# A four-layer transformer block chain: quantised FFN by token, layer norm shared out, and work moved across phase boundaries

### Which function is being tuned?

```python
def _layernorm(x, axis=-1, eps=1e-05):
    m = jnp.mean(x, axis=axis, keepdims=True)
    v = jnp.var(x, axis=axis, keepdims=True)
    return (x - m) / jnp.sqrt(v + eps)
...
def _mx_dequant(t):                      # the quantised FFN: blocks of 32 features of one token
    blocks = t.reshape(rows, feat // 32, 32)
    max_abs = jnp.max(jnp.abs(blocks), axis=-1)
    scales = jnp.maximum(max_abs / 448.0, 1e-30)
    q = (blocks / scales[..., None]).astype(jnp.float8_e4m3fn).astype(jnp.float32)
    return (q * scales[..., None]).reshape(rows, feat)

def _mx_linear(x2d, w):
    return _mx_dequant(x2d) @ _mx_dequant(w).T
...
gate = _mx_linear(x2d, gate_w); up = _mx_linear(x2d, up_w)
out = _mx_linear(jax.nn.silu(gate) * up, down_w)
...
x = x + attention(_layernorm(x), ...)     # and
x = x + ffn(_layernorm(x), ...)           # four times
```

### Which lines change?

1. Quantised FFN. The normalised input is quantised while tokens are on partitions, before it is turned back, and the turned-back copy is split. Its first products are made by token (the activations are the stationary side, 256 columns of gate and up weights the moving one), so a chunk's result has hidden units along the free axis and is quantised without a VectorE transpose. TensorE then transposes the rounded chunk, and high part and remainder are taken from PSUM. There are two sets of quantiser buffers. The remainder of the down weights moves from GpSimd to VectorE.
2. Layer norm. Of four tiles of a half VectorE normalises two, ScalarE the other two (scale and shift).
3. Boundaries. The transposes and statistics of half 0 for an FFN after rope are issued inside rope, before the last projection and the last residual addition. ScalarE runs one-element Sqrt and Silu activations ahead of need. The rope weights are loaded during the FFN before, and their high part and their remainder (one GpSimd operation) are taken near that FFN's beginning, not at its end.

```diff
+        def quant_blocks(dve, step, src, ta, tb, s):
+            n = src.shape[-1] // 32
+            am, sc, rc = s[:, 0, 0:n], s[:, 1, 0:n], s[:, 2, 0:n]
+            step(dve.tensor_reduce(am, src.rearrange("p (n c) -> p n c", c=32), AX_X, ALU.max,
+                                   apply_absolute_value=True))
+            step(dve.tensor_scalar(sc, am, 1.0 / 448.0, 1e-30, ALU.mult, ALU.max))
+            step(dve.reciprocal(rc, sc))
+            blocks, over = scaled(ta, s[:, 2])
+            step(dve.tensor_tensor(blocks, src.rearrange("p (n c) -> p n c", c=32), over, ALU.mult))
+            step(dve.tensor_scalar(tb.bitcast(I32), ta.bitcast(I32), 0x7F800000, None, ALU.bitwise_and))
+            return dve.tensor_scalar(tb, tb, 2.0 ** -6, FP8_ROUND, ALU.max, ALU.mult)
...
@@ SyncE: rope_moves, ffn_loads
+            def rope_weights(p):
+                if p < len(PHASES) and PHASES[p][0] == "rope":
+                    sp.wait_ge(x_out, 2 * (p - 1))
+                    sp.dma_start(rw_raw, rope_w[PHASES[p][1]]).then_inc(rw_in, 16)
...
                 for c in range(2):
                     w_load(c, c, True)
+                rope_weights(p + 1)
...
@@ GpSimd
             def rope(a, p):
                 if a > 0:
-                    pool.wait_ge(rw_hi, a + 2)
-                    pool.tensor_tensor(rw_lo_t, rw_raw, f32(rw_hi_t), ALU.subtract).then_inc(rw_lo, 1)
-                if a > 0:
...
+                def next_rope_lo():
+                    if p + 1 < len(PHASES) and PHASES[p + 1][0] == "rope":
+                        pool.wait_ge(rw_hi, PHASES[p + 1][1] + 2)
+                        pool.tensor_tensor(rw_lo_t, rw_raw, f32(rw_hi_t), ALU.subtract).then_inc(rw_lo, 1)
...
                     quant_round(pool, chain(pool, h_2), *hq_tmp[0], qs[:, 0]).then_inc(h_rd, 1)
+                    next_rope_lo()
                     for c in range(n):
                         if c + 1 < n:
                             split(c + 1, (c + 1) % 2, slice(0, 2 * D), w13_hi, w13_lo)
                         rounded(c, 0)
                         rounded(c, 1)
-                        split(c, c % 2, slice(2 * D, FW), w2_hi, w2_lo)
...
                 for c in range(peeled(fi)):
                     chunk(c, c % 2, c // 2, False, weighed(fi, c))
+                next_rope_lo()
@@ ScalarE
+            def normed(p, u):
+                act.wait_ge(ln_sh, 2 * p + u + 1)
+                for t in range(2, NT):
+                    j = NT * u + t
+                    i = act.activation(h_tok[:, j, :], PS[:, 4 + 2 * u + t // 2, (t % 2) * D:(t % 2) * D + D],
+                                       ACT.Identity, bias=shift[:, j:j + 1], scale=rstd[:, j:j + 1])
+                i.then_inc(ln_h2, 1)
...
                 if mx:
+                    next_rope_hi(p)
                     for c in range(n):
                         silu(c, 0)
+                        silu(c, 1)
                         if c:
                             g_split(c - 1, 0, c == 1)
-                        silu(c, 1)
                         if c + 1 < n:
                             w13_split(c + 1, (c + 1) % 2, 0, c == 0)
                         if c:
                             g_split(c - 1, 1, c == 1)
                         w2_split(c, c % 2, 0, c < 2)
-                    next_rope_hi(p)
+                    act.activation(exp_seed[:], col[:, 6:7], ACT.Sqrt)
                     g_split(n - 1, 0, False)
                     g_split(n - 1, 1, False)
...
@@ TensorE
                 out_turn(n0 + 15)
+                ln_forward(p + 1, [0])
                 pe.wait_ge(a_hi, 16 * (a + 1))
                 pe.wait_ge(a_lo, 16 * (a + 1))
                 for m in range(KC):
                     project(1, m)
...
+                def ab_tok(c, u):
...
+                    for j in range(NT):
+                        at = slice(u * H + j * P, u * H + j * P + P)
+                        mm = product(pe, PS[:, 4 + 2 * u + j // 2, j % 2 * D:j % 2 * D + D],
+                                     [(h_hi_t[:, k, at], h_lo_t[:, k, at], w_both(w_hi_t, s, k), w_both(w_lo_t, s, k))
+                                      for k in range(KC)])
+                    mm.then_inc(ab, 1)
+                def g_turn(c, u):
+                    pe.wait_ge(qg_r, 2 * c + u + 1)
...
+                    for j in range(NT):
+                        tr = pe.transpose(PS[:, 4 + 2 * u, j * P:j * P + P],
+                                          q_sets[c % 2][0][:, u, j * P:j * P + P], ident[:])
+                    tr.then_inc(g_q, 1)
...
+                for c in range(n + 1):
+                    if c < n:
+                        for u in range(2):
+                            ab_tok(c, u)
+                    for u in range(2):
+                        if c >= 1:
+                            g_turn(c - 1, u)
+                        if c >= 2:
+                            down(c - 2, u)
+                for u in range(2):
+                    down(n - 1, u)
@@ VectorE: layernorm, the chunks
-                    for t in range(NT):
+                    dve.scalar_tensor_tensor(shift[:, NT * u + 2:NT * u + NT], mv[:, NT * u + 2:NT * u + NT, 0], -1.0,
+                                             rstd[:, NT * u + 2:NT * u + NT], ALU.mult, ALU.mult).then_inc(ln_sh, 1)
+                    for t in range(2):
                         j = NT * u + t
                         s = dve.tensor_scalar(h_tok[:, j, :],
...
                 if mx:
                     for c in range(n):
-                        gate(c, 0, True)
+                        gate_tok(c, 0)
+                        quant_tok(c, 0)
+                        gate_tok(c, 1)
                         if c:
-                            quant_end(c - 1, 1)
                             g_rest(c - 1, 0)
-                        gate(c, 1, True)
-                        quant_end(c, 0)
+                        quant_tok(c, 1)
                         if c:
                             g_rest(c - 1, 1)
-                    quant_end(n - 1, 1)
+                        w2_rest(c)
```

More of the change, by code:

```diff
@@ L185, in build @@
         hq_tmp = [(tmp_a, tmp_b), tuple(q.rearrange("p u t -> p (u t)") for q in (qg_a, qg_b))]
-        h_q_t = [cw_t[:, u, :].rearrange("p (k t) -> p k t", k=KC) for u in range(2)]
+        q_sets = [tuple(q.rearrange("p (u t) -> p u t", u=2) for q in (tmp_a, tmp_b)), (qg_a, qg_b)]
         r = carve(AR)
@@ L220, in build @@
         x_out = sem("x_out")
-        ln_xT, ln_st, ln_mv, ln_sd, ln_rs, ln_h, ln_hT = (
-            sem(n) for n in ("ln_xT", "ln_st", "ln_mv", "ln_sd", "ln_rs", "ln_h", "ln_hT"))
+        ln_xT, ln_st, ln_mv, ln_sd, ln_rs, ln_sh, ln_h, ln_h2, ln_hT = (
+            sem(n) for n in ("ln_xT", "ln_st", "ln_mv", "ln_sd", "ln_rs", "ln_sh", "ln_h", "ln_h2", "ln_hT"))
         h_fr, h_2, h_rd = sem("h_fr"), sem("h_2"), sem("h_rd")
-        h_f32, h_q, h_hi, h_lo = sem("h_f32"), sem("h_q"), sem("h_hi"), sem("h_lo")
+        h_q, h_hi, h_lo = sem("h_q"), sem("h_hi"), sem("h_lo")
         rw_in, rw_in0, rw_hi, rw_lo = sem("rw_in"), sem("rw_in0"), sem("rw_hi"), sem("rw_lo")
@@ L563, in rounded @@
                     m = 2 * c + u
+                    ta, tb = q_sets[c % 2]
                     pool.wait_ge(qg_f, m + 1)
-                    quant_round(pool, chain(pool, qg_2, 2 * m), qg_a[:, u, :], qg_b[:, u, :],
-                                qs[:, u]).then_inc(qg_r, 1)
+                    quant_round(pool, chain(pool, qg_2, 2 * m), ta[:, u, :], tb[:, u, :],
+                                qs_by[:, 2 * (c % 2) + u]).then_inc(qg_r, 1)
                 split(0, 0, slice(0, 2 * D), w13_hi, w13_lo)
@@ L670, in layernorm @@
                 if mx:
-                    for u in range(2):
-                        act.wait_ge(ln_hT, 2 * p + u + 1)
-                        act.activation(h_q_t[u], PS[:, 4 + 2 * u:6 + 2 * u, :], ACT.Copy).then_inc(h_f32, 1)
+                    act.activation(exp_seed[:], col[:, 6:7], ACT.Silu)
                 for u in range(2):
                     n = 2 * p + u
[L676 to L681, removed]
+                    act.wait_ge(ln_hT, n + 1)
+                    src = PS[:, 4 + 2 * u:6 + 2 * u, :]
                     act.activation(h_hi_t[:, :, half(u)], src, ACT.Copy).then_inc(h_hi, 1)
@@ L720, in rope @@
                 rot_hi(2)
+                normed(p, 1)
                 rot_hi(3)
@@ L987, in ln_back, with mx_back @@
                                               h_tok[:, NT * u + t, k * P:k * P + P], ident[:])
+                    tr.then_inc(ln_hT, 1)
+            def mx_back(p):
+                for u, made in enumerate((h_rd, h_q)):
+                    pe.wait_ge(made, 1)
+                    for t in range(NT):
+                        for k in range(KC):
+                            tr = pe.transpose(PS[:, 4 + 2 * u + k, t * P:t * P + P],
+                                              hq_tmp[u][0][:, t * D + k * P:t * D + k * P + P], ident[:])
```

(76 more changed lines are left out.)

68 lines of the change are left out of this document (44 added, 24 removed).

### What did one profiled run look like?

How to read it: one execution, slowest core, us unless ns; L and a number is a source line. 1 busy time by engine, 2 the same in 40 slices (tenths; PEclk the granted TensorE clock), 3 DMA queues, 4 the chain that set the end, 5 groups by cost and what they waited for, 6 DMA issues and landing times.

```text
span 1336.9 us, 19018 instructions
## 1 busy us (share of the span) xinstructions
PE 1148.2 (86%) x6944; PEld 905.0 (68%) x6944; DVE 741.3 (55%) x1208; ACT 553.4 (41%) x992; POOL 668.4 (50%) x453
## 2 busy tenths in 40 slices
PE   3799889999689999864685879979879988999997
PEld 3577668777477887743564657758657766777776
DVE  4566543333448877888998646543546655333333
ACT  4366443333244444322222346633436744333332
POOL 1577214666325355324777467412357721666664
PEclk8899989999889999976887889989989998999999
DMA  3730113333101011010000452011083001334332
GB/s 123 199 85 1 33 27 103 109 109 109 68 20 64 32 32 43 1 36 0 1 1 0 128 145 44 2 48 51 32 223 93 2 25 31 109 109 109 109 109 75
DMA packets 42023, 88.29 MB, mean 66 GB/s; under 512 B 6976, under 2 KB 14144, under 8 KB 41696
## 3 DMA queue, kind: packets, MB, share of 16 engines
q1 hardware_dynamic: 41952, 87.33, 23.1%
HBM read 73.55 MB, written 13.76 MB: 65 GB/s over the span
## 4 chain that ended last, share of the span: by engine, by line
PE 72%; DVE 20%; issue 3%; ACT 2%; DMA 1%; POOL 1%; SPq 0%; POOLq 0%; DVEq 0%; ACTq 0%
PE PS L342 16%; PE PS L344 15%; PE PS L343 15%; PE PS L1073 6%; PE PS L1086 4%; PE PS L1056 4%; PE PS L1285 2%; PE PS L1094 2%; DVE AR L1642 2%; DVE AF L327 2%; DVE AF L321 2%; DVE AF L322 2%; DVE AF L329 2%; PE PS L1064 1%; DVE h_tok L1383 1%
## 5 line engine op out<-in xcount | busy, mean ns | idle before, releaser
L342 PE MATMUL PS<-h_hi_t,AR 128*128 128x512 f32 x624 | 259.0, 415 | 47.8 <-DVE h_lo_t L1408 21.3
L343 PE MATMUL PS<-h_lo_t,AR 128*128 128x512 f32 x624 | 254.5, 408 | 0.0
L344 PE MATMUL PS<-h_hi_t,AR 128*128 128x512 f32 x624 | 254.4, 408 | 0.0
L1627 DVE TENSOR_TENSOR AF<-AF,PS 128x512 f32<-128x512 f32 x114 | 78.2, 686 | 277.6 <-ACT AF L809 277.4
L543 POOL TENSOR_TENSOR AR<-AF,AR 128x256 fp32r<-128x256 f32 (+1 forms) x122 | 129.9, 1067 | 197.3 <-ACT AR L798 162.9
L513 POOL TENSOR_TENSOR AR<-AF,col 96x1024 fp32r<-96x1024 f32 x96 | 182.9, 1908 | 54.3 <-PE PS L1073 54.2
L550 POOL TENSOR_TENSOR AF<-AF 128x512 f32<-128x512 f32 x78 | 130.1, 1669 | 136.7 <-DVE AF L1627 136.7
L809 ACT ACTIVATE AF<-PS 128x512 f32<-128x512 f32 x122 | 73.1, 599 | 290.3 <-PE PS L344 290.3
L342 PEld LDWEIGHTS PS<-h_hi_t,AR 128*128 128x128 f32 x624 | 123.0, 197 | 82.0 <-POOL AR L543 24.3
L1491 DVE TENSOR_REDUCE AF<-PS 128x8 f32<-128x1024 f32 x96 | 117.5, 1224 | 102.2 <-PE PS L1056 102.2
L342 PE MATMUL PS<-AR 128*128 128x512 f32 x308 | 127.3, 413 | 22.2 <-DVE AR L1642 16.9
(11 more groups left out here) (188 smaller groups left out, 1842.6 us busy)
## 6 DMA issues: line engine op xcount, KB each, us to landing
AF<-in_ffn_w SPq DMA_DIRECT2D x53, 256.0 KB, 4.0
AF<-cw_tab SPq DMA_DIRECT2D x52, 256.0 KB, 4.0
turned<-AF SPq DMA_DIRECT2D x24, 512.0 KB, 3.1
AF<-turned SPq DMA_DIRECT2D x36, 256.0 KB, 5.1
AR<-turned SPq DMA_DIRECT2D x36, 256.0 KB, 6.1
AF<-in_ffn_w SPq DMA_DIRECT2D x53, 128.0 KB, 2.1
AF<-in_gqa_w SPq DMA_DIRECT2D x8, 640.0 KB, 4.7
AF<-in_ffn_w SPq DMA_DIRECT2D x8, 384.0 KB, 3.1
```

Of the source, the lines that this page charges most:

```text
L342: pe.matmul(dst, wh, mh, start=start and i == 0, stop=False)
L343: pe.matmul(dst, wh, ml, start=False, stop=False)
L344: last = pe.matmul(dst, wl, mh, start=False, stop=stop and i == len(sides) - 1)
L1627: dve.tensor_tensor(dst[:, u, :], sil_t[:, u, :], PS[:, 5 + 2 * u, :], ALU.mult).then_inc(gm, 1)
```

### How long did it take before?

| | before |
| --- | --- |
| time, median of 3 runs | 1335.05 us (1334.08 to 1336.18) |
| the profiled execution: time, span | 1338.72 us, 1336.9 us |
| busy: PE, DVE, ACT, POOL | 86%, 55%, 41%, 50% |
| mean granted TensorE clock | 0.935 |
| quantised FFN up to its first chunks, 586.0 to 632.0 us: PE, DVE busy; granted clock | 17.66, 39.17 us; 0.63 |
| its chunks, 665.0 to 705.4 us (three): PE, DVE, POOL busy; granted clock | 31.18, 38.95, 30.85 us; 0.87 |
| its end, 705.4 to 738.5 us: PE, DVE busy; granted clock | 19.42, 29.50 us; 0.78 |
| plain FFN of as many chunks, 876.0 to 962.0 us: PE, DVE busy; granted clock | 76.24, 34.96 us; 0.92 |
| from one 128x512 product to the next: at the full clock, at the half | 0.23 us, 0.43 us |

### What did the forecast say?

TensorE was taken to wait for others, mainly VectorE in the quantised FFN and normalisation at the boundaries. About 24 us there, 12 us after ropes and 3 us at other starts sum to 39, less 1 to 2: 1298 us, range 1284 to 1315.

### Faster or slower?

The edit saved 2.5% of the run time.

The changed kernel took 1301.38 us (1300.21 to 1304.34, four runs) against 1335.16 us of the kernel before in the same series: ratio 0.975, 95% interval 0.9733 to 0.9768. That is 33.8 us less, inside the predicted range and 3.4 us above the predicted 1298 us. The sum held, but not for all the reasons given: the term for the quantised FFN's chunks failed, and a gain that was in no term took its place.

What follows compares the result with a forecast made beforehand.

Steps and rivals of the forecast that it cites:

- the term for the quantised FFN's chunks: Quantised FFN's steady chunks: less VectorE work cuts a chunk from about 13.45 to 11.2 us, 8 x 2.2 = 18 us gained.
- side costs: Table loads and casts put elsewhere, taking 1 to 2 us off the 39 us sum.
- The start and end of that FFN: Quantised FFN: first chunk about 7 us earlier; moving a GpSimd operation frees 4.7 us at the end, takes some 3.5 back.
- The boundaries: After each rope, the first product starts 3.9 us earlier, three times: 12 us; the other four starts about 3 us.
- the other phase starts: The other four starts, one of them waiting for weights, give about 3 us.
- The way to a slower kernel: TensorE at half clock in the quantised FFN's new chunks: 32 us lost against 21 us gained elsewhere, 1346 us; slower 0.04.

### Why was the prediction right in its sum and wrong in two terms?

**The outcome.** 1301.38 us against a forecast of 1298 us (1284 to 1315). The main cause of the 33.8 us is not one but three of about the same size, read from kernels that have only some of the parts: the place of two large tiles in SBUF 8.7 to 12.6 us, the boundaries with the shared layer norm 12.0 us, the quantised FFN by token 8.8 us, each uncertain by some 4 to 6 us. The forecast had nothing for the first, about 15 us less 1 to 2 us of side costs for the second, and about 24 us for the quantised FFN, whose phase became 9.8 us shorter. That the sum held is luck: a gain that nobody foresaw stood in for one that failed.

**The cause not foreseen: an 8-element tile moved the weights.** The tile for the layer norm's shift is declared ahead of the two arenas, the large tiles with the weights and the work buffers, and moves them from 32 bytes above a multiple of 64 bytes to such a multiple (by the declared sizes). With an unused tile of that size alone the kernel before took 1326.17 us against 1338.77 us, 0.9906; with an unused tile of 64 bytes its ratio was 0.9981; with the changed kernel moved back by another 32 bytes the ratio was 0.9815 instead of 0.975. In the last routed FFN the mean distance between products of 512 columns was 0.2332 us at the old place and 0.2280 us at the new one, at the full granted clock in both. That is why the last two FFNs gained more than their earlier start; the first also gained 1.4 us more, which the place does not clearly explain. The gate and up products gained (0.2333 to 0.2271 us) though of what they read only the weights had moved. Whether the weight loads gain, or other engines that work in the arenas disturb TensorE less, was not tried, and no run shows why the place matters. About half of this was lost again in that FFN: once per chunk TensorE now waits for GpSimd's remainder of the down weights.

**The chunk of the quantised FFN was mis-sized: 11.2 us forecast, 13.17 us measured, 13.22 us before.** This is the step that failed, 18 us of the sum. The forecast saw rightly what leaves VectorE: four transposes and half of the remainder subtractions, 4.2 us. For the weight remainder, a busier GpSimd and the new order of waits together it took back some 2 us, and that was too little. First, in the steady chunks 3.5 us came back through the product with the scales (789 to 1068 ns), the raising to a least value (427 to 790), the scales (212 to 748) and the weight remainder (1110 ns, forecast 0.6 us). With GpSimd's rounding cut to 32 of 512 columns these fell to 713, 427, 370 and 430 ns, a chunk to 10.46 us, and the kernel to 0.9547 of before. The transposes, by contrast, had run at about 0.71 us beside the same GpSimd: 2.8 of the 4.2 us removed were work that GpSimd does not stretch. Second, the new chunk is a closed round, product, transpose, down product, cast, remainder, quantiser, next product, in which VectorE stood up to 1.2 us for the cast that waited for the down product. Over the eight chunks VectorE's work fell by 0.84 us per chunk and its idle time rose by 0.78 us, so that nothing was left. With that one down product issued earlier a chunk took 12.15 us, 1.02 us less, two thirds of it idle time and a third work, and the kernel 0.9686 of before, 8.5 us better than the change.

**The start and end of that FFN were right.** Quantising before the transpose was to bring the first chunk 7 us earlier; it came 6.8 us earlier after the phase's start, and with that FFN alone made as before 6.2 us later again. Moving the GpSimd operation of 5.60 us (the remainder of the rope weights) away from the end, where it held a subtraction for 5.32 us, was to free 4.7 us there and take 3.5 us back at the first chunk: the end became 3.6 us shorter, and at the first chunk an operation on 16 numbers stood 2.60 us.

**The boundaries were right.** A first product 3.9 us earlier in each FFN behind a rope was forecast; 3.9, 3.8 and 3.9 us were measured, through the statistics ahead of the last addition, no 1.28 us table load, and a normalisation of 0.99 us beside ScalarE's 1.02 us in place of 1.90 us. With the quantised FFN as before and all the rest changed, the kernel stood at 0.9816, 12.0 us below the 0.9906 of the unused tile alone. The forecast was about 13 us, 3 us of them for the other phase starts; those 3 us are too small to be told from the noise between runs.

**The way to a slower kernel did not come.** Half clock in all the new chunks was the rival, 1346 us. In the steady chunks the granted clock was 0.88, before 0.87; some products of 256 columns did come 0.21 us instead of 0.12 us apart after TensorE had stood 1.9 us. With the rounding cut to 32 columns, where TensorE was busy 9.87 of 10.48 us, it was 1.00.

### What carries over to other kernels?

Before crediting a change, look at the distance between like instructions in a stretch that the change should not touch: when it moved, test what was declared ahead of the large tiles, with an unused tile of the same size. Work taken from VectorE is worth its own time only if what stays does not contend with GpSimd; price what stays at its length beside a busy GpSimd (here products and subtractions of two SBUF tiles, and scalings and masks of one, were stretched), and prefer inputs in PSUM. When stages are put in a new order, walk the round of one chunk by the trace and look for a wait on work that could be issued earlier.

### What did the runs show of the hardware that was not expected?

Products of 512 columns in three fp32r passes came 0.2280 us apart with the arenas at a multiple of 64 bytes and 0.2325 to 0.2332 us apart 32 bytes above one, in five kernels, always at the full granted clock; for this kernel the place was worth 0.65 to 0.94%. The Trainium skill says in "SBUF — State Buffer", section "Operand start alignment", that an operand must start at a multiple of its element size, and that this is about legality, not speed. Both places here are multiples of it, and they differ in speed. A VectorE operation on 16 numbers per partition stood 2.60 us behind a GpSimd operation of 5.13 us, so an operation's size is no measure of what GpSimd can do to it. What it does depends on when the two meet: with one down product issued earlier the raising to a least value fell from 790 to 428 ns on average, with GpSimd as busy as before (9.0 us per chunk, 8.9 us without the edit).
